# Edge records of a graph network: two bucket transfers underway behind the edge loop, and the bucket table laid lane by lane

### Which function is being tuned?

```python
    x = x + _L0_gnn_ref(_layernorm(x), edge_index, ...)
    x = x + _L0_ffn_ref(_layernorm(x)[None], ...)[0]
    x = x + _L1_gnn_ref(_layernorm(x), edge_index, node_vec1, ...)     # four blocks
    x = x + _L1_ffn_ref(_layernorm(x)[None], ...)[0]                   # top-2 experts
    x = x + _L2_gnn_ref(_layernorm(x), edge_index, edge_type_8, edge_weight, ...)
    ...

def _L1_ffn_ref(x, w_gating, w1, w2):
    dispatch, combine, loss = top2_gating(x, w_gating)
    expert_inputs = einsum('bnd,bnec->ebcd', x, dispatch)
    hidden = relu(einsum('ebcd,edh->ebch', expert_inputs, w1))
    expert_outputs = einsum('ebch,ehd->ebcd', hidden, w2)
    return einsum('ebcd,bnec->bnd', expert_outputs, combine)

def _L2_gnn_ref(x, edge_index, edge_type, edge_weight, W, a_src, a_dst, et_emb, ...):
    e = leaky_relu(e_src + e_dst) * (1.0 + et_emb[edge_type]) * edge_weight[:, None]
    e_max = zeros.at[dst].max(e); e = exp(e - e_max[dst])
    e_sum = zeros.at[dst].add(e); alpha = e / (e_sum[dst] + 1e-10)
    out = zeros.at[dst].add(h_src * alpha[:, :, None])
    ...
```

### What does the change do?

The number of bucket transfers underway behind the loop goes from one to two; a constant of its own keeps the record transfers at one. A slot s of the bucket order, with q = s // 128 and r = s % 128, is stored in row r * 104 + q of `tab_bucketed` instead of row s, and the read back into `rec` takes the table with each lane's 104 records (1,664 bytes) side by side instead of 128 records apart. The cast that made `pos` from the slot becomes a multiply-add of r and q, some steps further down VectorE's program.

```diff
-        IN_FRONT, BEHIND_LOOP = 2, 1
+        IN_FRONT, BEHIND_LOOP, OF_RECORDS = 2, 2, 1
...
             od.link(V.tensor_reduce(tmp_e, before9.rearrange("p k t -> p t k"), AX, ALU.add))
-            V.tensor_copy(pos[:], tmp_e).then_inc(pos_ready, 1)
             od.link(V.tensor_scalar(q_f, tmp_e, 1.0 / P, -63.5 / P, ALU.mult, ALU.add))
             od.link(V.tensor_scalar(q_f, q_f, ROUND, None, ALU.add))
             V.tensor_scalar(q_f, q_f, -ROUND, None, ALU.add).then_inc(slot_ready, 1)
             dve.wait_ge(slot_ready, 1)
             od.link(V.scalar_tensor_tensor(out=r_f, in0=q_f, scalar=-float(P), in1=tmp_e, op0=ALU.mult, op1=ALU.add))
+            V.scalar_tensor_tensor(out=pos[:], in0=r_f, scalar=float(ST), in1=q_f, op0=ALU.mult, op1=ALU.add).then_inc(pos_ready, 1)
...
-            nc.gpsimd.dma_start(rec[:], tab_bucketed.rearrange("(q r) k -> r q k", r=P)).then_inc(bucketed_loaded, 16)
+            nc.gpsimd.dma_start(rec[:], tab_bucketed.rearrange("(r q) k -> r q k", r=P)).then_inc(bucketed_loaded, 16)
...
-                few_underway(pool, q, RECORDS, BEHIND_LOOP)
+                few_underway(pool, q, RECORDS, OF_RECORDS)
```

### What did one profiled run look like?

One profiled execution on the slowest core, in us unless ns is written; L12 is line 12 of the kernel. 1 busy time (PEld: TensorE's weight loads), 2 busy tenths in 40 slices (PEclk: granted clock), 3 DMA queues, 4 the chain that ended last, 5 costly groups with the idle time before them and its releaser, 6 DMA issues.

```text
span 1824.3 us, 23037 instructions
## 1 busy us (share of the span) xinstructions
PE 1594.4 (87%) x7110; PEld 880.6 (48%) x7111; DVE 898.4 (49%) x2199; ACT 501.0 (27%) x1607; POOL 642.5 (35%) x748
## 2 busy tenths in 40 slices
PE   6989999998697999999993496679699899999698
PEld 3534444446354546464551373524244455555455
DVE  8878888887634443433433035978722101011322
ACT  1134444446422414232230112411210211111233
POOL 5867787772332322223233812537500000000000
PEclk9999999998798999999996697579899999999899
DMA  7030101006323142222212572566515222210020
GB/s 308 4 103 24 58 24 58 24 7 169 84 71 125 53 90 78 79 84 56 86 37 87 131 250 79 163 149 186 162 69 190 69 75 69 98 58 23 10 60 18
DMA packets 132572, 162.75 MB, mean 89 GB/s; under 512 B 62041, under 2 KB 74601, under 8 KB 132114
## 3 DMA queue, kind: packets, MB, share of 16 engines
q1 hardware_dynamic: 105888, 116.45, 20.6%
q0 software_dynamic: 18752, 29.91, 6.2%
q10 hardware_dynamic: 7858, 15.44, 2.5%
HBM read 145.87 MB, written 15.88 MB: 89 GB/s over the span
## 4 chain that ended last, share of the span: by engine, by line
PE 69%; DMA 14%; DVE 11%; issue 3%; ACT 2%; POOL 1%; DVEq 0%; ACTq 0%; POOLq 0%
PE psum L377 68%; DMA tab_sorted<-rec,pos 12%; DVE arena L2586 2%; DVE stats L468 1%; DVE ring L1277 1%; PE psum L1008 1%; PE psum L2245 0%; POOL arena L624 0%; DMA arena<-tab_x 0%; DMA tab_x<-xn,gate 0%; POOL tab_x L2288 0%; ACT arena L2837 0%; DMA x<-in_x 0%; DVE xn L2038 0%; DVE mv L469 0%
## 5 line engine op out<-in xcount | busy, mean ns | idle before, releaser
L377 PE MATMUL psum<-arena 128*128 128x24 bf16 (+8 forms) x2026 | 325.8, 319 | 30.8 <-DVE arena L654 12.8
L377 PE MATMUL psum<-arena,ring 128*128 (+1 forms) x1504 | 325.4, 363 | 9.3 <-issue 6.2
L377 PE MATMUL psum<-xT,ring 128*128 128x384 f32 x928 | 319.4, 506 | 10.1 <-ACT ring L3020 4.2
L377 PEld LDWEIGHTS psum<-arena 128*128 128x128 bf16 (+5 forms) x2026 | 199.3, 149 | 163.5 <-issue 74.7
L377 PE MATMUL psum<-ring,arena 128*128 128x512 f32 (+1 forms) x592 | 271.1, 605 | 7.3 <-ACT arena L2837 3.8
L377 PE MATMUL psum<-ring,xT 128*128 128x512 f32 x552 | 252.3, 609 | 2.9 <-DMA bc<-in_wide 1.8
L377 PEld LDWEIGHTS psum<-xT,ring 128*128 128x128 f32 x928 | 182.4, 198 | 140.6 <-issue 30.0
L377 PEld LDWEIGHTS psum<-arena,ring 128*128 128x128 bf16 (+1 forms) x1504 | 139.2, 115 | 130.3 <-issue 28.9
L2128 POOL DMA_INDIRECT tab_sorted<-rec,pos x104 | 99.9, 961 | 242.6 <-DMA tab_sorted<-rec,pos 226.0
L1059 ACT ACTIVATE ring<-ring 128x128 f32<-128x128 f32 x416 | 123.3, 297 | 173.3 <-DVE ring L1343 173.3
L377 PEld LDWEIGHTS psum<-ring,arena 128*128 128x128 f32 (+1 forms) x592 | 102.6, 187 | 133.7 <-issue 132.6
(11 more groups left out here) (456 smaller groups left out, 1635.4 us busy)
## 6 DMA issues: line engine op xcount, KB each, us to landing
ring<-in_L_ffn_w SPq DMA_DIRECT2D x22, 1024.0 KB, 8.3
ring<-in_L_gnn_m_w SPq DMA_DIRECT2D x8, 1024.0 KB, 6.1
ring<-in_L_ffn_expert_weights SPq DMA_DIRECT2D x8, 1024.0 KB, 5.4
ring<-tab_key ACTq DMA_DIRECT2D x24, 256.0 KB, 3.2
ring<-in_L_gnn_Wv SPq DMA_DIRECT2D x5, 1024.0 KB, 5.1
tab_w<-xn SPq DMA_DIRECT2D x6, 768.0 KB, 14.4
ring<-in_L_gnn_Ww SPq DMA_DIRECT2D x4, 1024.0 KB, 17.1
ring<-in_L_gnn_wq SPq DMA_DIRECT2D x4, 1024.0 KB, 6.3
```

Of the source, the lines that this page charges most:

```text
L377: return nc.tensor.matmul(o, a, b, start=start, stop=stop)
```

### How fast was the old version?

| | |
|---|---|
| time before, median of three | 1818.19 us (1817.63 to 1823.83) |
| profiled execution, its own time | 1826.41 us |
| its span | 1824.3 us |
| busy: PE, DVE, ACT, POOL | 1594.4, 898.4, 501.0, 642.5 us |
| mean granted TensorE clock | 0.928 |
| chain that ended last | PE 69%, DMA 14%, DVE 11% |
| of it, `tab_sorted` transfers | 12% |
| GpSimd's idle time behind `tab_sorted` transfers | 226.0 us in 101 waits |
| GpSimd's idle time behind `tab_bucketed` transfers | 178.7 us in 81 waits |

### Did it help?

New time over old: 0.983, so faster.

The changed kernel takes 1790.73 us (median of four runs, 1787.34 to 1794.78) against 1821.01 us for the kernel before in the same comparison (four runs, 1817.63 to 1825.90): a ratio of 0.983, with a 95% interval of 0.980 to 0.986. It is faster by about 30 us.

The account below looks back on a forecast made before the run. GpSimd's string of small transfers, not TensorE, was taken to bound the kernel. Dispatch 32.3 us earlier, less 3, plus 1, gave 30 us off and 1788 us, range 1781 to 1799.

Parts of the forecast that it names:

- the string of small transfers: GpSimd ahead of layer 1's dispatch: 90 or so us shorter, only 32.3 us counting, as the dispatch then waits for places.
- Which places the dispatch waits for: Layer 1's dispatch: after the second places at 984.3, three transfers remain, 1.27 us apart, the last issued near 987.0.
- The price of a bucket transfer with two underway: Behind the edge loop: 1.7 to 2.4 us each, so the 76 take 130 to 180 us and 75 to 125 go.
- The layout: Bucket table's read back in long lane pieces: perhaps 8 us more dropped from GpSimd's string.
- Three microseconds taken off: Layer 1's dispatch now meets the last expert weights loading: 3 us taken off the gain.
- One microsecond given for a shorter pause of TensorE: TensorE ahead of layer 1's experts: its shorter pause adds 1 us to the gain.
- The feared way to a slower time: Layer 1's blocks: paired scatters delay weight loads by over 32 us, ending near 1830 us; held unlikely, slower given 0.03.

Follow-up runs that it names:

- the second comparison: Four follow-up kernels beside 13 runs of the kernel before (median 1822.96 us); the whole change, with SyncE's loaded count's bounds looked at, took 1790.94 us.
- the other four kernels: Against the kernel before: two underway with old layout 1790.91 us, layout alone 1811.00, whole change plus records two at a time 1791.99, whole change again 1790.94.

### Why was the prediction right, and which terms were off?

The main cause of the 30 us: before, TensorE stood idle for 47 us ahead of layer 1's experts, because GpSimd could issue the dispatch of the rows only after its string of 76 bucket transfers, a read back of the bucket table and 104 record transfers. With two bucket transfers underway the string ends 113 us earlier, and the dispatch starts when VectorE has computed the places, the row numbers that it needs. TensorE's pause shrinks from 47.0 to 13.0 us. With two bucket transfers underway and the old layout of the table, the kernel took 1790.91 us, as long as with the whole change.

**That the string of small transfers was on the path, up to the places and no further: right.** The forecast counted 32.3 us of a string shortened by about 90, because VectorE's places were ready at 984.3. Both sides of this limit were measured. With the layout changed alone the string stays longer than the way to the places, and its saving of about 10 us, in the trace, appears in the time as 12.0 us. With the record transfers overlapped too, the string ends 145 us earlier than in the changed kernel and the time stays (1791.99 against 1790.94 us).

**Which places the dispatch waits for: a small miss.** The forecast let the dispatch's last three transfers follow the second set of places, so that the last would be issued near 987.0. In the changed kernel GpSimd waited for the first set and made all six transfers back to back from there; the second set was ready 0.7 us before it was needed. In the kernel before, the first set was made here:

```profile
980.32 0.17 DVE L2333 CAST gate<-gate 128x3 int32<-128x3 f32 x1
```

With the changed kernel's 7.24 us from this row to the last issue (977.99 to 985.23), that issue would have come at 987.6, which is 31.8 us earlier than 1019.35 instead of 32.3.

**The price of a bucket transfer with two underway: right.** The forecast took 1.7 to 2.4 us from the transfers ahead of the edge loop (1.65 us each); it was 1.89 us. One at a time, a transfer costs GpSimd's own 0.96 us and then the wait until it has landed; two at a time, GpSimd makes the next one meanwhile. The trace shows a landing of 2.1 us in the median for 2 KB. The Trainium skill, "DMA: Bandwidth & Descriptors", section "Anatomy of one DMA", gives about 2.0 us of fixed time for one transfer from GpSimd, most of it the confirmation of the last write. The 2.1 us, counted from the start of GpSimd's instruction, agree with that total; the instruction itself runs for the first 0.96 us of them, and what fills the rest no run here shows apart.

**The layout: the term was too small, without effect on the time.** The forecast took perhaps 8 us off the read back; its landing fell from 16.0 to 2.6 us, 13.4 us. With two transfers underway this is pure slack: that kernel with the old layout takes 1790.91 us, with the new one 1790.94 us.

**Three microseconds taken off, for the dispatch meeting the last expert weights: wrong.** The three last weight loads were issued from 962.7 to 966.4, and the last of them landed 8.0 us after its issue, by 974.4; the dispatch began at 978.9. Its six transfers landed in 2.7 us each in the median, faster than before (4.8 us), and from the last issue to TensorE's start it is 7.5 us instead of 9.8: 2.2 us gained where 3 were taken off. Before, the two reads of the sorted table were issued at 1013.9 and 1014.3, when the last record had landed, and ran beside the dispatch, the second until 1025.3; the changed kernel issues them at 966.7 and 967.1, ahead of the dispatch, and the second lands at 981.7, beside its first three transfers. The traces go together in this: with the layout changed alone the reads are issued behind the string too, at 1003.7, and the dispatch lands in 4.8 us. The move of the reads was not tried by itself, so the cause of the shorter landings stays open.

**One microsecond given for a shorter pause of TensorE: wrong.** After 13 us of pause TensorE started at the same granted clock of 0.50, the lower level of 1.2 GHz, as after 47 us, and the first sixteen matmuls took 3.70 us in both. The clock had fallen ahead of the pause: it was 0.50 from 972 to 980 before and from 970 to 978 in the changed kernel, where TensorE was busy for 2.29 of 8 us in both. The windows behind the pause, first of the kernel before, then of the changed one (window, its length, busy us of PE, PEld, DVE, ACT and POOL with instruction counts, granted clock, DMA share, GB/s):

```profile
1029.00:1036.30 7.30, 6.42 (x29) 6.05 (x30) 0.00 (x0) 1.96 (x4) 6.88 (x6) 0.50 0.19 72
```

```profile
992.00:1000.00 8.00, 6.47 (x29) 6.11 (x30) 0.00 (x0) 1.96 (x4) 7.61 (x5) 0.50 0.28 105
```

**The feared way to a slower time, scatters holding up the weight loads of layer 1's blocks: not seen.** From the first bucket transfer behind the loop to the first places it was 568.9 us in the changed kernel and 569.2 us before, and 569.2 us with bucket and record transfers all two at a time. TensorE was busy for 514.1 us from 411 to 978 in the changed kernel and for 516.5 us from 411 to 980 before.

The sum, 1788 us, was 2.7 us under the measured 1790.73; 1788 came from 1818.19 less 30, and the kernel before has a median of 1821.01 us with the fourth run, so that the difference, 30.3 us, fits better than the time. In the second comparison the difference is 32.0 us (1822.96 against 1790.94).

The two profiled executions differ by more, 36.5 us. Of that, 31.8 us are the earlier dispatch, 2.2 us its faster arrival, and 2.3 us stem from places that were ready earlier, mostly because the edge loop ended earlier (the buckets begin at 409.10 instead of 411.13); in the other four kernels the buckets begin between 409.51 and 411.09, so this is no part of the change. The profiled execution of before took 1826.41 us, 5.4 us above the median of its kernel, and that of the changed kernel 0.8 us below; these 6.2 us are what 36.5 has over 30.3, and no trace shows where a usual execution of the kernel before is shorter. In the traces the change is thus worth 34 us. That the forecast of 30 met the medians so closely is in part luck: it was read from an execution of the kernel before that took longer than most, and its two small terms, -3 and +1 us, were both wrong and took 2 us off.

### What carries over to other kernels?

When a string of small transfers holds up an engine in order, look at what the instruction behind the string waits for otherwise: the distance to that second condition is the most that any shortening can bring. Allowing a second transfer underway took 44% off the price of a transfer that is mostly waiting for its landing (3.35 to 1.89 us here), and a change of layout, or overlapping the record transfers too, added only slack once the path had moved. Rows of the wait list show the turn plainly: the wait changes sides, from TensorE's and VectorE's work waiting for GpSimd to GpSimd waiting for VectorE.

### What did the runs show of the hardware?

- The addresses hardly mattered to these scatters: 76 transfers two at a time take 145.7 us with the old layout and 143.4 us with the new one; one at a time 254.9 and 255.2 us.
- They mattered to the read back of 208 KB: in pieces of 16 bytes it took GpSimd 4157 ns to make and landed after 16.0 us; in pieces of 1,664 bytes 592 ns and 2.6 us. The Trainium skill, "DMA: Bandwidth & Descriptors", section "Specifications", asks for at least 512 bytes a piece for the full rate; these two times agree with its direction.
- The kernel became steadier: 17 runs of before range over 16.9 us (1812.96 to 1829.84), 16 runs of the kernels with two buckets underway over 7.4 us (1787.34 to 1794.78). Single transfers of the string landed in 2.1 to 7.5 us, so a path through some 180 of them one after another might be thought to vary more than one through TensorE. But ten runs with the layout changed alone, whose string is still on the path, range over only 8.7 us (1806.98 to 1815.65), so the cause stays open.
